# Scores of two more attention units from split operands, and the expert weights split two units later

## The edit

The units whose scores are made of parts become 3 to 9 instead of 3 to 7, and the four pieces of the expert weights are split in slots 10 to 13 instead of 8 to 11.

```diff
-W_HI_UNIT = (8, 9, 10, 11)
-
-PARTS = range(3, 8)
+W_HI_UNIT = (10, 11, 12, 13)
+
+PARTS = range(3, 10)
 ROUTE_UNIT = (11, 12, 13, 14)
```

## The program it belongs to

```python
def _L0_xattn_ref(latents, context, ...):
    lat = layer_norm(latents, ln_lat_g, ln_lat_b)
    ctx = layer_norm(context, ln_ctx_g, ln_ctx_b)
    q = (lat @ Wq).reshape(b, n, HEADS, DHEAD).transpose(0, 2, 1, 3)
    k, v = jnp.split(ctx @ Wkv, 2, axis=-1)
    ...
    k = apply_rope(k, cos[None, None], sin[None, None])
    attn = jnp.clip(jnp.einsum('bhnd,bhsd->bhns', q, k) * scale, -11.0, 11.0)
    out = jnp.einsum('bhns,bhsd->bhnd', softmax(attn), v)
    return out.transpose(0, 2, 1, 3).reshape(b, n, INNER) @ Wo + bo

def _moe_forward(hidden_states, router_w, w1, b1, w2, b2):
    logits = jnp.einsum('th,eh->te', x, router_w)
    topk_logits, topk_idx = jax.lax.top_k(logits, K)
    combine = ...  # softmax of the two logits, at their experts
    hmid = gelu(jnp.einsum('th,efh->etf', x, w1) + b1[:, None, :])
    y = jnp.einsum('etf,ehf->eth', hmid, w2) + b2[:, None, :]
    return jnp.einsum('eth,te->th', y, combine)

x = x + _L0_xattn_ref(_layernorm(x), ctx_1024, ...)
x = x + _L0_ffn_ref(_layernorm(x), ...)
```

## Where the time went without the edit

| | |
|---|---|
| median of 3 runs | 282.23 us (281.87 to 282.28) |
| profiled execution, its own time | 281.91 us |
| its span | 280.0 us |
| TensorE busy | 267.7 us (96%) |
| VectorE busy | 227.7 us (81%) |
| ScalarE busy | 169.8 us (61%) |
| GpSimd busy | 201.4 us (72%) |
| granted TensorE clock | 0.999 |

### One profiled run, no edit

One profiled execution on the slowest core, in us unless ns is written; L12 is line 12 of the kernel. 1 busy time (PEld: TensorE's weight loads), 2 busy tenths in 40 slices (PEclk: granted clock), 3 DMA queues, 4 the chain that ended last, 5 costly groups with the idle time before them and its releaser, 6 DMA issues.

```text
span 280.0 us, 6684 instructions
## 1 busy us (share of the span) xinstructions
PE 267.7 (96%) x2663; PEld 207.0 (74%) x2663; DVE 227.7 (81%) x380; ACT 169.8 (61%) x258; POOL 201.4 (72%) x153
## 2 busy tenths in 40 slices
PE   7898899989999799999999999999999999989994
PEld 7786677667777679676867876776887688858882
DVE  5999778889888997649799994899969998964543
ACT  2766967577685844465566526555555465758782
POOL 2357977889698588568679885448695767868881
PEclk9999999999999999999999999999999999999999
DMA  6990000000060000003540000150000800000101
GB/s 206 344 314 2 0 2 1 2 0 2 5 153 2 0 4 2 0 4 91 139 152 0 2 2 0 45 110 2 1 2 8 278 20 2 1 1 0 40 0 37
DMA packets 12206, 13.85 MB, mean 49 GB/s; under 512 B 1224, under 2 KB 9864, under 8 KB 12048
## 3 DMA queue, kind: packets, MB, share of 16 engines
q1 hardware_dynamic: 11904, 13.30, 16.4%
q10 hardware_dynamic: 272, 0.13, 0.2%
HBM read 12.84 MB, written 0.59 MB: 48 GB/s over the span
## 4 chain that ended last, share of the span: by engine, by line
PE 67%; POOL 11%; DVE 9%; issue 6%; ACT 5%; POOLq 1%; DVEq 0%; ACTq 0%
PE ps L538 17%; PE ps L558 17%; POOL w_split L1534 10%; PE ps L450 8%; PE ps L451 6%; PE ps L452 6%; PE ps L603 4%; PE ps L579 3%; PE ps L456 2%; PE ps L699 2%; ACT e_buf L875 1%; DVE rope_s L1102 1%; DVE ps L1107 1%; ACT cT_all L831 1%; POOL rstd L1440 1%
## 5 line engine op out<-in xcount | busy, mean ns | idle before, releaser
L1450 POOL TENSOR_TENSOR half_sum<-e_buf 128x512 f32<-128x512 f32 x64 | 92.6, 1468 | 38.9 <-DVE e_buf L1139 38.7
L875 ACT ACTIVATE e_buf<-ps 128x1024 f32<-128x1024 f32 x64 | 63.5, 1025 | 47.8 <-PE ps L538 47.8
L1139 DVE TENSOR_SCALAR e_buf<-e_buf 128x1024 f32<-128x1024 f32 x64 | 68.3, 1088 | 16.2 <-ACT e_buf L875 16.2
L558 PE MATMUL ps<-e_buf,v_sb 128*64 128x256 f32 x512 | 58.8, 382 | 0.3 <-DVE logits L1204 0.3
L558 PEld LDWEIGHTS ps<-e_buf,v_sb 128*64 128x64 f32 x512 | 35.8, 137 | 20.5 <-issue 4.1
L1534 POOL TENSOR_TENSOR w_split<-e_buf,w_split 128x512 fp32r<-128x512 f32 x31 | 39.7, 1291 | 13.1 <-ACT w_split L1019 12.4
L538 PE MATMUL ps<-q_sb,k_rot 32*128 32x256 f32 x704 | 44.4, 388 | 0.8 <-ACT q_sb L853 0.7
L1458 POOL TENSOR_TENSOR key_sum<-half_sum 128x512 f32<-128x512 f32 x30 | 42.3, 1432 | 2.7 <-PE ps L579 1.7
L538 PEld LDWEIGHTS ps<-q_sb,k_rot 32*128 32x128 f32 x704 | 34.0, 184 | 10.1 <-issue 6.9
L1019 ACT CAST w_split<-e_buf 128x512 fp32r<-128x512 f32 x32 | 19.7, 615 | 11.9 <-DVE e_buf L1373 11.2
L865 ACT COPY v_sb<-ps 128x512 f32<-128x512 f32 x32 | 18.7, 588 | 11.4 <-PE ps L452 9.6
(11 more groups left out here) (156 smaller groups left out, 533.2 us busy)
## 6 DMA issues: line engine op xcount, KB each, us to landing
o_scaled<-recips SPq DMA_DIRECT2D x6, 512.0 KB, 6.0
w_ffn_raw<-w_t SPq DMA_DIRECT2D x1, 1024.0 KB, 5.8
w_ffn_raw<-w_t SPq DMA_DIRECT2D x2, 512.0 KB, 6.2
w_ffn_raw<-shares SPq DMA_DIRECT2D x4, 256.0 KB, 3.6
e_buf<-shares SPq DMA_DIRECT2D x4, 256.0 KB, 5.9
cT_all<-ctx_in SPq DMA_DIRECT2D x1, 768.0 KB, 8.0
e_buf<-wk SPq DMA_DIRECT2D x1, 512.0 KB, 4.1
e_buf<-wq SPq DMA_DIRECT2D x1, 512.0 KB, 4.9
```

The lines of the kernel that those rows point to most:

```text
L558: ins = mm(bank(PV_B)[DH * odd:DH * odd + DH, pair * NQ:(pair + 1) * NQ], v_sb[:, n % 2, kt, h * DH:(h + 1) * DH], e_at(n, kt // 2)[:, h, ...
L875: nc.scalar.activation(e_at(n, r)[:, 2 * i:2 * i + 2, :, :].rearrange("p h k q -> p (h k q)"), flat(ps[i][:, :, :]), ACT.Exp, scale=SCALE) ...
L1139: v.tensor_scalar(e, e, E_MIN, E_MAX, ALU.max, ALU.min).then_inc(clip_done, 1)
L1450: ins = nc.gpsimd.tensor_tensor(half_sum[:, r, heads, :], e[:, heads, 0, :], e[:, heads, 1, :], ALU.add)
```

## Forecast, written ahead of the run

TensorE was taken to set the pace until VectorE catches up in units 13 and 14. Subtractions add 3.0 - 0.4 = 2.6 us, parts remove 1.24, net +1.4 us: 283.6 us, range 281.6 to 285.4.

## On the chip

Change in run time: +1.1%.

The changed kernel takes 285.26 us (284.78 to 285.77, 5 runs) against 282.09 us (281.87 to 282.28, 5 runs): a ratio of 1.0113, 95% interval 1.0098 to 1.0128. It is slower by 3.2 us. The profiled execution has a span of 283.3 us against 280.0 us, both at a granted clock of 1.00 (0.998 and 0.999), so the clock plays no part.

The account below looks back on a forecast made before the run.

Parts of the forecast that it names:

- The step that failed: Units 8 and 9 on TensorE: two passes each, 1.94 us falling to 1.63, so 1.24 us go from the path.
- should fit: Slots 6 to 8: added subtractions on VectorE, about 0.7 us each, and ScalarE's work fit; VectorE loses the weight split, has idle time.
- Two moved subtractions at 1.5 us each: Ends of slots 12 and 13 on VectorE: 1.5 us each, 3.0 less 0.4 of slack, 2.6 us added.
- The 0.4 us to hide in: Slack in unit 14: rotated keys finished at 186.26 us, TensorE's values that need them begin at 186.66.
- GpSimd's work beside it: VectorE's subtraction of 1024 columns: 1.22 us in slot 9, 2.29 in slot 10, where GpSimd worked beside it.
- The strongest other way: Routing's normalisation, mostly waiting in 4.13 us, absorbs the subtraction; about 0.5 us delay, near 281.5 us; faster by over 0.2%: 0.15.
- The selector load and ScalarE's copies: Slot 11: ScalarE's wait for the selector load, issued behind the second weight half, may add some tenths, inside the range.

## Looking back

### Why the prediction was half right

The prediction forecast slower, by 1.4 us, and named VectorE's weight subtractions in slots 12 and 13 as the cause. (A slot is one unit's turn on every engine.) The direction and the cause hold; the size was less than half of the 3.2 us measured.

**The main cause** of the slower time is that two subtractions of 1024 columns for the expert weights were moved to the ends of slots 12 and 13, into VectorE's queue ahead of the rotation of the next keys, where nothing of them can be hidden. With that move alone, without the parts of units 8 and 9, the kernel took 285.21 us, the same as the whole change (285.26). With the whole change kept and the same two subtractions put into the middle of slot 12, where VectorE had waited 3.93 us for ScalarE, it took 282.21 us: 3.05 us came back.

**The step that failed: scores from parts are 0.31 us shorter in each of four passes, so 1.24 us go from the path.** Nothing of it reached the end. Each pass did fall from 1.94 to 1.63 us, and slots 8 and 9 together became 1.25 us shorter. But the query part of unit 9 cost 0.77 us in slot 7. There VectorE's low part of the queries stood ahead of the last clip and the residual; it waited 4.10 us for ScalarE's copy, and TensorE, whose sums use the bank that the residual reads, waited 0.71 us. With that one instruction behind the residual the kernel took 284.46 us, 0.80 us less. Slot 6 lost another 0.15 us; VectorE was already full there, but this was not tested as the cause. And 0.34 us were lost behind slot 15, where VectorE stands still in each of the four kernels with these parts and in neither of the two without; why is open. That makes -1.25 + 0.77 + 0.15 + 0.34 = 0.01 us, and the timed runs agree: 285.26 us with the parts, 285.21 without. (The saving can reach the end: with both that instruction and the two weight subtractions moved to better places the kernel took 281.50 us, 0.2% less than before.) The prediction had said that the added work in slots 6 to 8 "should fit", since VectorE had idle time there. It had 3.04 us of it in slot 7, but behind the residual, and the new instruction came in front: an idle time helps only what stands where it falls.

**Two moved subtractions at 1.5 us each, less 0.4 us that the first could hide, 2.6 us added.** Measured by TensorE's starts it was 2.10 us by slot 14 and 2.98 us by the weighing in slot 15. Two things were off. The 0.4 us to hide in were not there: they were read from a piece of the chain of waits at 186.66 us, but TensorE's first product that needs the rotated keys began at 186.42 us, only 0.16 us behind the end of the rotation. And the two subtractions cost 2.1 and 0.9 us, not 1.5 each; that the two add up to the 3.0 us forecast is luck. The first took 1.22 us, not 2.29, but it also lengthened what stood behind it: the four normalisations of the first tokens took 5.11 us instead of 4.13. Before, the first of them slipped in ahead of GpSimd's additions in 0.34 us and three took about 1.3 us beside an addition each; now the subtraction has that place, and all four took about 1.3 us. The traces show this; no run took GpSimd's additions away.

The prediction also gave GpSimd's work beside it as what made such a subtraction take 2.29 us in slot 10 and not 1.22 as in slot 9. GpSimd added beside both. In slot 9 VectorE started 0.16 us ahead of it, in slot 10 it started 0.45 us behind.

**The strongest other way**, that the normalisations absorb the subtraction because they spend their time waiting, came out with the opposite sign: they got longer. The waiting was not a fixed span with room in it, but turns taken with GpSimd, and the subtraction was one turn more.

**The selector load and ScalarE's copies** were allowed some tenths. They cost nothing: with both copies crowded into slot 12 and the loads still late, the time from slot 10 to the weighing in slot 15 was 64.18 us, as before.

The sum with the measured terms, from the traces: 2.98 us for the move and 0.01 us for the parts make 3.0 us, against the 1.4 us forecast; the profiled spans differ by 3.3 us. The other 0.33 us are a difference ahead of slot 6, where the kernels do the same. The kernel with the move alone has 0.46 us there, though it too does the same work up to that point, so this is a difference between executions.

### What to carry to other kernels

Idle time of an engine counts only at the place in its instruction order where it falls. Ahead of adding an instruction, ask what it will wait for, and what stands behind it: here an instruction of 0.69 us waited 4.10 us and held a residual behind it, and two subtractions of 1.2 us cost 3.0 us at the ends of two slots and nothing in the middle of one. When work is shifted later to free a buffer, look at the slots that receive it more than at those that lose it.

### What the runs showed of the hardware

A short VectorE instruction beside GpSimd's additions cost a turn and not its own length: a normalisation of 128 columns took 0.34 us ahead of them and 1.3 us in turns with them. The duration of a subtraction of 1024 columns depended on its neighbours, 1.21 to 1.22 us where it began ahead of GpSimd and 2.29 us where it began behind, so its duration in one slot doesn't say what it will cost in another. And the fast one in slot 12 was no cheaper: it took 1.22 us, the addition beside it took 2.18 us instead of 1.3, and the rotation behind both came 2.10 us later.
